# The second head's position tables copied out of PSUM by VectorE instead of ScalarE

## The diff under test

`take_table` is divided. ScalarE copies the tables of even steps (first head), VectorE those of odd steps (second head), to the same places and from the same bank. On VectorE the copy stands ahead of the step's two reductions, and behind them in step 3. ScalarE's waits for a free buffer remain with the first head.

```diff
--- before.py
+++ after.py
@@ -985,10 +985,9 @@
             def take_table(p, u):
                 act.wait_ge(tab_ready, p * STEPS + u + 1)
                 c = u // HP
-                if u % HP == 0:
-                    wait_pos(act, tab_lo, (p - 1) * STEPS + HP * c + HP)
-                    wait_pos(act, tab_written[c % TGS], rounds_of(p, c) * 16)
-                act.activation(tab[c % TGS][:, u % HP, :], tab_bank[:, 0:TW], ACT.Identity).then_inc(tab_taken, 1)
+                wait_pos(act, tab_lo, (p - 1) * STEPS + HP * c + HP)
+                wait_pos(act, tab_written[c % TGS], rounds_of(p, c) * 16)
+                act.activation(tab[c % TGS][:, 0, :], tab_bank[:, 0:TW], ACT.Identity).then_inc(tab_taken, 1)
 
             def exp(n, s):
                 wait_pos(act, av_done, n * STEPS + s + 1 - PTS)
@@ -1005,7 +1004,7 @@
 
             def body(n, on):
                 for s in range(STEPS):
-                    if table_place(s) != LATE and on(2):
+                    if table_place(s) != LATE and s % HP == 0 and on(2):
                         take_table(n + 2, s)
                     if on(0):
                         exp(n, s)
@@ -1013,7 +1012,7 @@
                         copy_o(n - 1)
                     if s == OUT and on(-1):
                         take_outputs(n - 1)
-                    if table_place(s) == LATE and on(2):
+                    if table_place(s) == LATE and s % HP == 0 and on(2):
                         take_table(n + 2, s)
 
             turns(body)
@@ -1063,10 +1062,16 @@
                 dve.tensor_tensor(att[:].rearrange("p x (h v) -> p x h v", h=HP), outs[:, :, :, 0:HD],
                                   rden[:].unsqueeze(3).to_broadcast([P, NTI, HP, HD]), ALU.mult).then_inc(att_done, 1)
 
+            def take_table(p, u):
+                dve.wait_ge(tab_ready, p * STEPS + u + 1)
+                dve.tensor_copy(tab[u // HP % TGS][:, 1, :], tab_bank[:, 0:TW]).then_inc(tab_taken, 1)
+
             def body(n, on):
                 for s in range(STEPS):
                     if s in TURNS and on(1):
                         set_mrow(n + 1, TURNS.index(s))
+                    if table_place(s) != LATE and s % HP == 1 and on(2):
+                        take_table(n + 2, s)
                     p, w = max_of(n, s)
                     if on(p - n):
                         i, kh = w // 2, w % 2
@@ -1077,6 +1082,8 @@
                                .then_inc(mx_done, 1)
                         if w % (STEPS // 2) == STEPS // 2 - 1:
                             negate(p, w // (STEPS // 2))
+                    if table_place(s) == LATE and s % HP == 1 and on(2):
+                        take_table(n + 2, s)
                     if s == OUT + 1 and on(-1):
                         normalise(n - 1)
```

## The computation

```python
def _L0_attn_b_ref(x, Wqkv, bqkv, Wr, br):
    ...
    content = jnp.einsum('bhik,bhjk->bhij', q, k) / scale
    idx = jnp.arange(s)
    offsets = jnp.clip(idx[None, :] - idx[:, None], -w, w) + w
    rp = jnp.einsum('bhik,rk->bhir', q, Wr) + br
    pos = jnp.take_along_axis(rp, jnp.broadcast_to(offsets, (b, h, s, s)), axis=-1)
    attn = jax.nn.softmax(content + pos, axis=-1)
    out = jnp.einsum('bhij,bhjk->bhik', attn, v)
```

## Baseline

| what | value |
|---|---|
| time, median of three | 6303.85 us |
| profiled execution | 6308.36 us, span 6306.6 us |
| TensorE busy | 5711.6 us (91%) |
| VectorE busy | 4653.1 us (74%) |
| ScalarE busy | 4259.2 us (68%) |
| GpSimd busy | 4189.3 us (66%) |
| copies of tables, ScalarE, L991 | 2048 of 493 ns, 1008.8 us busy |
| exponentials, ScalarE, L997 | 4096 of 596 ns; 425.7 us idle before them, 395.3 us of it until TensorE's scores |
| row maxima, VectorE, L1075 | 4096 of 685 ns; 1153.1 us idle before them, 1152.9 us of it until TensorE |
| 3000 to 4000 us, busy | TensorE 978.39, VectorE 700.55, ScalarE 770.26, GpSimd 822.15 us |

### Profiler output for the unedited kernel

The page is one execution under the profiler, slowest core; times in us unless marked ns, Lnnn a source line. Parts: engine busy times, 40 slices in busy tenths (PEclk is TensorE's granted clock), DMA queues, the critical chain, the costliest instruction groups (busy, mean ns, idle before and its releaser), DMA issues. The chain is left out here.

```text
span 6306.6 us, 148338 instructions
## 1 busy us (share of the span) xinstructions
PE 5711.6 (91%) x58240; PEld 3139.5 (50%) x58240; DVE 4653.1 (74%) x7917; ACT 4259.2 (68%) x7858; POOL 4189.3 (66%) x4596
## 2 busy tenths in 40 slices
PE   5888888886999999999999999999999999999677
PEld 3444444442555555555555555555555555554445
DVE  6888888885767766676767677667777677775999
ACT  4545455552777777777777777777777777776454
POOL 3444444444888888888888888888888888885111
PEclk9888898986999999999999999999999999999888
DMA  1221222225777777777777777777777777774332
GB/s 54 64 82 62 82 63 81 72 69 157 216 221 220 217 223 221 219 222 222 221 218 220 223 220 220 221 222 220 219 220 221 220 220 222 222 217 148 123 111 87
DMA packets 835630, 1101.26 MB, mean 175 GB/s; under 512 B 69937, under 2 KB 780661, under 8 KB 834933
## 3 DMA queue, kind: packets, MB, share of 16 engines
q1 hardware_dynamic: 834932, 1091.77, 56.8%
HBM read 568.20 MB, written 523.23 MB: 173 GB/s over the span
## 5 line engine op out<-in xcount | busy, mean ns | idle before, releaser
L1075 DVE TENSOR_REDUCE at_mx_sb<-at_mx 128x1 f32<-128x512 f32 x4096 | 2634.0, 685 | 1153.1 <-PE at_mx L1151 1152.9
L997 ACT ACTIVATE at_p<-at_st 128x512 f32<-128x512 f32 x4096 | 2226.2, 596 | 425.7 <-PE at_st L1121 395.3
L972 POOL TENSOR_TENSOR at_pos<-at_win,at_one 128x384 f16<-128x384 f32 x2048 | 1697.3, 829 | 626.3 <-DMA at_win<-scr_tab 623.4
L974 POOL TENSOR_TENSOR at_pos<-at_win,at_pos 128x384 f16<-128x384 f32 x2048 | 1882.4, 919 | 160.7
L991 ACT ACTIVATE at_tab<-at_tab_bank 128x384 f32<-128x384 f32 x2048 | 1008.8, 493 | 628.8 <-PE at_tab_bank L1163 599.4
L1185 PE MATMUL at_o<-at_p,at_v 128*32 128x256 f32 x16384 | 1309.0, 391 | 0.2
L1138 PE MATMUL at_mx<-at_k,at_q 55*128 55x128 f16 (+3 forms) x6912 | 1029.2, 292 | 2.1 <-DVE at_mx_sb L1075 0.9
L1110 PE MATMUL at_st<-at_q,at_k 55*128 55x512 f16 (+3 forms) x6912 | 1017.4, 295 | 0.8 <-ACT at_p L997 0.2
L1121 PE MATMUL at_st<-at_ident_h,at_pos 128*128 128x128 f16 x11264 | 967.0, 219 | 0.0
L1121 PEld LDWEIGHTS at_st<-at_ident_h,at_pos 128*128 128x128 f16 x11264 | 737.2, 98 | 75.1 <-issue 57.2
L1163 PE MATMUL at_tab_bank<-at_wt,at_q 51*128 51x384 f16 x2048 | 675.9, 330 | 92.8 <-DMA at_q<-scr_far 29.8
(11 more groups left out here) (185 smaller groups left out, 6415.5 us busy)
## 6 DMA issues: line engine op xcount, KB each, us to landing
scr_tab<-at_tab SPq DMA_DIRECT2D x1024, 384.0 KB, 3.5
at_win<-scr_tab SPq DMA_DIRECT2D x1024, 384.0 KB, 4.2
at_k<-scr_k SPq DMA_DIRECT2D x768, 64.0 KB, 2.9
scr_v<-pj_vp SPq DMA_DIRECT2D x32, 1024.0 KB, 5.3
at_v<-scr_v SPq DMA_DIRECT2D x128, 256.0 KB, 3.1
pj_xl<-in_x SPq DMA_DIRECT2D x32, 512.0 KB, 6.2
scr_x<-pj_xb SPq DMA_DIRECT2D x32, 512.0 KB, 3.0
at_q<-scr_q SPq DMA_DIRECT2D x256, 64.0 KB
```

The lines of the kernel that those rows point to most:

```text
L972: pool.tensor_tensor(part[:, 0:TW], src[:], one[:].to_broadcast([P, TW]), ALU.mult).then_inc(tab_hi, 1)
L974: pool.tensor_tensor(part[:, LO:WW], src[:], part[:, 0:TW], ALU.subtract).then_inc(tab_lo, 1)
L997: act.activation(pt[s % PTS][:, hh * CH:(hh + 1) * CH], st[unit(n, s, hh) % RING][:], ACT.Exp)\
L1075: dve.tensor_reduce(mx[i // NT][:, kh, hh * NT + i % NT:hh * NT + i % NT + 1], mx_bank[unit(p, w, hh) % RING][:], AX_X, ALU.max, negate=True)\
```

## Forecast, written ahead of the run

TensorE sets the pace in attention; the copies count where it waits for VectorE at the turns: 0.35 + 0.12 = 0.47 us per pair, 60 us over 128 pairs, three quarters taken, 46 us, giving 6350 us (6306 to 6388).

## On the chip

Run time went up by 1.1%.

| | before | after |
|---|---|---|
| time, median | 6304.3 us (4 runs) | 6371.89 us (4 runs, 6367.08 to 6373.91) |
| ratio, 95% interval | | 1.0106 [1.0094, 1.0118] |
| profiled execution, span | 6306.6 us | 6368.1 us |
| ScalarE busy | 4259.2 us (68%) | 3768.7 us (59%) |
| VectorE busy | 4653.1 us (74%) | 5128.3 us (81%) |

The account below looks back on a forecast made before the run.

Parts of the forecast that it names:

- The main cause: Step 5, VectorE: the copy follows normalise without idle time and pushes the negation that TensorE needs about 0.5 us later.
- 0.35 us for the first turn: Step 5 copy delays the negation about 0.5 us; TensorE's load started some 0.15 us after it; 0.35 us counted per pair.
- ScalarE's relief: Attention, ScalarE: removing its 0.49 us copies brings almost nothing forward, since it still waited for scores before the exponentials.
- The rival forecast: TensorE's score loads: half of 61.8 us waits per 1000 us goes, 31 us in each, near 6172 us; chance of faster 0.08.
- The odd steps other than 3 and 5: Odd steps other than 5 and 13, VectorE: the reductions slide by 0.1 to 0.3 us into slack.
- The discount on the first turn: Some pairs have more slack at the first turn, so three quarters of 60 us were taken, 46 us.
- The second turn: Step 13: reductions start 0.12 us later; TensorE already waits 0.26 us for the negation, so all 0.12 us counts.

## Review

### Why the forecast of slower held, and where its terms were off

The forecast was 6350 us (6306 to 6388), slower; measured were 6371.89 us against 6304.3, 67.6 us slower.

**The main cause, as forecast.** A pair of heads has 16 steps and two turns, at steps 6 and 14, where TensorE transposes the negated maxima of half the pair. One of the eight copies per pair, that of step 5, costs most of the time. VectorE normalises the outputs of the pair before (a reciprocal and a multiply) at the end of step 4 and runs from there without idling into the reductions of step 5 and the small instruction behind them, the negation, which TensorE needs at the first turn. The copy stands in that chain. With this copy alone on VectorE the kernel took 6351.64 us, 45.2 us over before; with this one alone put back on ScalarE it took 6319.95 us in place of 6371.89. In the traces the first turn (from the exponentials of step 6 to those of step 7) grew from 3.32 to 3.71 us per pair, 0.38 x 128 = 49 us with unrounded means. The copy of step 5 alone and the other seven alone cost 45.2 and 13.5 us, 58.7 together; the shortfall against 67.6 lies within the intervals of these runs (38 to 59 us and 8 to 21 us).

**Its 0.35 us for the first turn was near the 0.38, in part by luck.** It took 0.5 us for the copy and 0.15 us of slack between the negation and TensorE's load. The copy's record is longer, 0.56 us, but records of VectorE instructions in a row overlap by up to 0.08 us, and relative to the exponentials of step 5 the negation ended 0.44 us later on average. From the end of the negation to the matmul group it was 0.11 us on average before the change and 0.06 us, without slack, after it, so the slack was about 0.06 us. 0.44 - 0.06 is 0.38: the prediction had both terms too large, and their errors cancelled for the most part.

**ScalarE's relief brought nothing, as forecast.** Its copies had lain in time in which the scores for the exponentials were not ready. With 490 us of work gone, its idle time before the exponentials rose from 425.7 to 1052.0 us, and TensorE's loads waited for exponentials as long as before (61.4 us in 1000, against 61.8). The rival forecast, in which half of those 61.8 us would go and the time fall to 6172 us, had no part in it.

**The odd steps other than 3 and 5 had slack, as forecast.** With six of the eight copies on VectorE (all but those of steps 3 and 5) the kernel took 6315.37 us, 8.9 us over before (0.03% to 0.22%), and its profiled execution has pairs as long as before, 33.37 us. VectorE's share of 81% is not what costs: in the traces the copies of steps 1, 7, 9, 11 and 15 lengthened no step by more than 0.01 us.

**The discount on the first turn was wrong.** The prediction worked out 60 us and took three quarters of it, 46 us, because some pairs would have more slack at the first turn. It was the other way round. The pair whose timeline it read was a lenient one: the multiply of normalise had taken 0.42 us there, its minimum, while its median over the trace of the kernel before is 0.76 us and its maximum 1.18. In 84 of 124 first turns of the kernel before, TensorE went on as soon as the negation ended (less than 0.08 us), with no slack at all. The discount took 14 us off the sum and is the largest part of the 21.9 us by which 6350 fell short.

**The second turn was sized at 0.12 us and grew by 0.03.** Even this cannot be told from zero: the two kernels without a copy on VectorE in step 13, the one before and the one with step 5 alone, have 3.31 and 3.26 us there. The prediction had the start of the reductions move by 0.12 us and all of it count. They did end 0.08 us later (median, relative to the exponentials of step 13), but what TensorE waits for there is the negation, and its end is mostly set by GpSimd. In 95 of 128 second turns of the kernel before, the negation began while a GpSimd instruction ran and lasted over 0.3 us, against 0.19 us when alone, and each of these ended 0.05 us after that instruction. Starting later, it ended at nearly the same time after those exponentials: at 1.53 us on average where it was 1.49 (median 1.47 where it was 1.50).

**A term was missing.** At step 3 the chain is table, copy, table in one PSUM bank with TensorE waiting, and who copies sets its length: 557 ns on VectorE (estimated at 500) against 491 ns on ScalarE. The distance from step 3 to 4 grew by 0.07 us, 9 us in all, by the traces; the times of the runs scatter too much to confirm it. The Trainium skill, in "VectorE: DVE Perf Modes", section on the TRN2 errata, gives a copy from PSUM on VectorE 120 + 384 cycles at 0.96 GHz, an estimate of 525 ns; the trace's 557 ns is longer and decides.

**How the queue makes the cost.** The copy is not costly by itself: with normalise moved two steps later and all eight copies left on VectorE, the first turn took 3.21 us, less than before the change, and the kernel 6334.65 us in place of 6371.89. What was gained there was partly paid back in step 7 (1.85 to 2.05 us), where normalise now held up the next copy and reductions.

What stays open: the six copies outside steps 3 and 5 left 8.9 us in the median of ten runs, and the one trace of that kernel is of an execution that did not show them (6306.34 us).

### What to carry to other kernels

An engine that is idle a quarter of the time can still have one full stretch that feeds another engine's wait. Before moving work to it, list its instructions in that stretch and ask in which of them it runs without a gap into the thing that somebody waits for; price the move there. The rest is free only where nobody waits for the moved instruction itself: here the copy of step 3 cost 0.07 us per pair by the traces, because the next table waited for it. Take the slack over many rounds and not from one example, the more so when an instruction in the chain varies in length (here the multiply, 0.42 to 1.18 us).

### What the runs showed of the hardware

Of VectorE's instructions in the attention, those with two inputs in SBUF stretched when GpSimd was running, and only those. The negation (128x8, at least 0.19 us) lasted up to 0.95 us and normalise's multiply (at least 0.42 us) up to 1.18 us in the kernel before. Of the others, the copy from PSUM stayed between 0.54 and 0.56 us in 1024 instances, 868 of which began while a GpSimd instruction ran, and the addition with one input in PSUM (`set_mrow`) at 0.69 us in all 256. The timeline of the kernel before at a second turn shows it:

```profile
3029.70 0.83 POOL L972 TENSOR_TENSOR at_pos<-at_win,at_one 128x384 f16<-128x384 f32 x1
3029.98 0.59 DVE L1048 TENSOR_TENSOR at_mneg<-at_mx_sb 128x8 f16<-128x8 f32 x1
3030.60 0.91 POOL L974 TENSOR_TENSOR at_pos<-at_win,at_pos 128x384 f16<-128x384 f32 x1
```

The negation starts 0.28 us into the GpSimd instruction, which ends at 3030.53, and ends at 3030.57; the next GpSimd instruction starts after it. By the Trainium skill, "SBUF — State Buffer", section "Who interferes with whom", a VectorE instruction with two SBUF inputs contends with a GpSimd instruction that reads SBUF, and one with at most one SBUF input, outside the two-port modes, does not; the trace agrees on both, with 0.19 to 0.95 us for the one kind and 0.54 to 0.56 us for the other.

The wait goes both ways. In the kernel before, 90 of GpSimd's 4096 instructions on `at_pos` lasted over 0.03 us longer than the median of their line (0.83 and 0.92 us), and 89 of these overlapped a multiply of normalise. The longest stands beside the short multiply of the timeline that the prediction read, of a pair in which GpSimd waited and not VectorE:

```profile
3012.20 1.20 POOL L974 TENSOR_TENSOR at_pos<-at_win,at_pos 128x384 f16<-128x384 f32 x1
```

The profile counts all of this as busy time of the engine that waits.
